# A state-space mixer with an expert layer: output projection and routing in one pipeline over token blocks

### What is the reference?

```python
def layer(x):                                   # x: (16, 256, 256)
    p = layernorm(x) @ W_in.T                   # val 512, gate 512, B, C (32 heads x 128 each), dt 32
    val = silu(causal_conv4(val) + conv_b)
    Y = chunked_scan(val, B, C, softplus(dt + dt_bias), A_log, D)    # per head, over time
    x = x + (Y * silu(gate)) @ W_out.T
    z = layernorm(x)
    logits = z @ gate_w.T                       # (16, 256, 8)
    topw, sel = top_k(logits, 2)
    topw = softmax(topw, axis=1)                # over the 256 tokens of a sequence, for each of the two ranks
    for e in range(8):                          # c[t]: weight of expert e for token t, 0 if not selected
        h = silu(z @ w_up.T + 2 * z @ up_A[e].T @ up_B[e].T) * (z @ w_gate.T + 2 * z @ gate_A[e].T @ gate_B[e].T)
        mixed += c * h
        lora += 2 * (c * h) @ down_A[e].T @ down_B[e].T
    return x + mixed @ w_down.T + lora
```

### What was edited?

The output stage and routing become one stage, `stage_back`, unrolled over 11 steps. At step s TensorE computes the gate of block s, projects block s-1, transposes block s-2 and computes and transposes the logits of block s-3. Moments are taken a block at a time. The gate of block 0 is computed inside the heads' stage, into four banks that stay allocated across stages, and the gate's weights are split there a few units before the end. y is stored in the layout that the gate's block is read in: two transfers a block rather than eight. The experts' weights are loaded and split at set steps. Routing is done in two parts: blocks 0 and 1 inside the pipeline, blocks 2 to 7 inside the first steps of the experts' stage. Block 0's split tokens, masks and shares stay in or are loaded into SBUF before the experts' stage begins. Some of the experts' buffers lie in space that the earlier stage used.

The diff, cut: the removed bodies of `stage_mixer_out` and `stage_route` and the declarations are left out.

```diff
--- before.py
+++ after.py
@@ -112,6 +112,7 @@
...
+        ps_o, ps_t = keep["banks"][0:2], keep["banks"][2]
+        ps_v = [[keep["banks"][3], sc.bank("ps_v01")], [sc.bank("ps_v10"), sc.bank("ps_v11")]]
...
+        SPLIT_GATE = (UNITS - 15, UNITS - 13)
...
             def store(i):
-                first = i // NBLK * SEQS + 2 * (i % NBLK)
+                g, q = i // NBLK, i % NBLK
                 for a in range(GH // PH):
                     h = 2 * i + a
                     sp.wait_ge(y_evac, h + 1)
-                    sp.dma_start(d["y"][first:first + 2, a * PCH:(a + 1) * PCH, :].rearrange("s c l -> c s l"),
-                                 yst[h % 4][:].rearrange("c (s l) -> c s l", s=2)).then_inc(y_out[h % 4], 16)
+                    row = g % 2 * GCH + a * PCH
+                    sp.dma_start(d["y"][q, row:row + PCH, g // 2, :], yst[h % 4][:]).then_inc(y_out[h % 4], 16)
...
@@ -620,6 +623,19 @@
...
+            def first_gate(ct):
...
+                if ct == 0:
+                    pe.wait_ge(wgate.lo_done, KT)
+                    pe.wait_ge(cumT_done, CPS * CH)
+                if ct == 2:
+                    pe.wait_ge(bl_done, 2 * UNITS)
+                bank = keep["banks"][ct]
+                for kt in range(KT):
+                    three_passes(pe, bank[:], wg_h[:, kt, ct * P:(ct + 1) * P], wg_l[:, kt, ct * P:(ct + 1) * P],
+                                 xh[:, kt, 0:BLK], xl[:, kt, 0:BLK], kt == 0, kt == KT - 1)
...
+                if t == UNITS:
+                    first_gate(0)
                 if 1 <= t <= UNITS:
                     scores_and_values(t - 1, t - 3 if t >= 3 else None)
+                if t == UNITS:
+                    first_gate(1)
                 if t > UNITS:
                     values(t - 3)
+                if t == UNITS + 1:
+                    first_gate(2)
+            first_gate(3)
...
@@ -774,6 +797,10 @@
                         copy_rows(SEQS - 4 + t)
                     if g + 1 < GROUPS and to_split(q, j) is not None:
                         split_weights(g + 1, to_split(q, j))
+                    if t in SPLIT_GATE:
+                        kt = SPLIT_GATE.index(t)
+                        act.wait_ge(wgate.loaded[0], 16)
+                        act.activation(wg_h[:, kt, :], wgate.raws[0][:, kt, :], ACT.Copy).then_inc(wgate.hi_done, 1)
...
-            wgate.split_hi(act)
...
+                    if t in SPLIT_GATE:
+                        kt = SPLIT_GATE.index(t)
+                        v.wait_ge(wgate.hi_done, kt + 1)
+                        v.tensor_tensor(wg_l[:, kt, :], wgate.raws[0][:, kt, :], f32(wg_h[:, kt, :]), ALU.subtract
+                                        ).then_inc(wgate.lo_done, 1)
...
-            wgate.split_lo(v)
...
@@ -991,404 +1021,525 @@
...
+class Routing:
+    PARTS = ((0, 2), (2, NBLK))
+    def __init__(self, sc, place):
...
+        a, b = self.PARTS[p]
+        return range(a // 2, b // 2)
+    def find(self, v, p, r):
+        a, b = self.PARTS[p]
+        on = slice(a * TPB, b * TPB)
+        tiles = (b - a) * TPB
+        wide = [P, tiles, E]
+        best, lg, cand, step = self.best_of[:, on], self.lg[:, on, :], self.cand[:, 0:tiles, :], self.step
+        done = 9 * p + 5 * r
+        if r == 1:
+            v.scalar_tensor_tensor(lg, self.hot[:, on, 0, :], -3.0e38, lg, ALU.mult, ALU.add).then_inc(step, 1)
+            v.wait_ge(step, done)
+        v.tensor_reduce(best, lg, AX_X, ALU.max).then_inc(step, 1)
+        v.wait_ge(step, done + 1)
+        v.tensor_copy(self.top[p][:, :, r, :].rearrange("p c s -> p s c"), best.rearrange("p (s c) -> p s c", c=CPS)
+                      ).then_inc(self.top_done, 1)
+        v.tensor_tensor(cand, lg, best.unsqueeze(2).broadcast_to(wide), ALU.is_equal).then_inc(step, 1)
+        v.wait_ge(step, done + 2)
+        v.tensor_tensor(cand, cand, self.rank.unsqueeze(1).broadcast_to(wide), ALU.mult).then_inc(step, 1)
+        v.wait_ge(step, done + 3)
+        v.wait_ge(self.top_done, 2 * p + r + 1)
+        v.tensor_reduce(best, cand, AX_X, ALU.max).then_inc(step, 1)
+        v.wait_ge(step, done + 4)
+        v.tensor_tensor(self.hot[:, on, r, :], cand, best.unsqueeze(2).broadcast_to(wide), ALU.is_equal
+                        ).then_inc(self.hot_done, 1)
+        v.wait_ge(self.hot_done, 2 * p + r + 1)
...
+        LOADS = {1: (("au", "ag", "wu"), out_w, 1), 2: (("bu", "bg"), route_w, 1), 4: (("wg",), expert_w, 2),
+                 5: (("da", "db"), expert_w, 5), 6: (("wd",), expert_w, 6)}
+        SPLITS = {3: ("bu", "bg"), 4: ("au", "ag", "wu"), 5: ("wg",), 7: ("da", "wd"), 8: ("db",)}
...
         @block.sync
...
+            for s in range(LASTSTEP):
+                if live(s + 1):
                     for half in range(2):
...
+                        load_y(s + 1, half)
+                if s == 0:
+                    load_x(1)
+                if live(s - 2):
+                    m = s - 2
+                    sp.wait_ge(x_done, 2 * (m + 1))
+                    sp.dma_start(d["x1"][:, m * TPB:(m + 1) * TPB, :], x_sb[m % 2][:]).then_inc(x1_out[m % 2], 16)
+                    if live(s):
+                        load_x(s)
+                if s in LOADS:
+                    labels, last, count = LOADS[s]
+                    sp.wait_ge(last.lo_done, count)
+                    for label in labels:
+                        expert_w.load(sp, label)
+                if 0 < s - 3 < NBLK:
+                    m = s - 3
+                    sp.wait_ge(hi_done, m + 1)
+                    sp.dma_start(d["x2h"][m], f32(x2h[place(m)][:])).then_inc(x2_out[(m - 1) % 2], 16)
+                    sp.wait_ge(lo_done, m + 1)
+                    sp.dma_start(d["x2l"][m], f32(x2l[place(m)][:])).then_inc(x2_out[(m - 1) % 2], 16)
+                if s == 7:
+                    routing.store(sp, d, 0)
+                if s == 8:
+                    sp.wait_ge(routing.out, routing.stored(0))
+                    for r in range(2):
+                        sp.dma_start(msk0[:, r, :], d["hot"][r * E:(r + 1) * E, 0:BLK].unsqueeze(1)
+                                     .broadcast_to([E, R, BLK])).then_inc(first_in, 16)
+                    sp.dma_start(wbc0[:], d["soft"][:, 0:BLK].partition_broadcast(P)).then_inc(first_in, 16)
+            sp.wait_ge(first_in, 48)
+            for k in range(2):
...
         @block.tensor
...
+            def gate(n):
+                cols = slice(n * BLK, (n + 1) * BLK)
+                for ct in range(CT):
+                    pe.wait_ge(sg_done, ct + 1 if n == 1 and ct < 2 else CT * n + ct - 1)
+                    for kt in range(KT):
+                        last = three_passes(pe, ps_g[ct % 2][:], wg_h[:, kt, ct * P:(ct + 1) * P],
+                                            wg_l[:, kt, ct * P:(ct + 1) * P], xh[:, kt, cols], xl[:, kt, cols],
+                                            kt == 0, kt == KT - 1)
+                    last.then_inc(g_done, 1)
+            def project_out(m):
+                k = m % 2
+                if m == 0:
+                    pe.wait_ge(out_w.lo_done, 1)
+                    pe.wait_ge(sg_done, CT)
+                pe.wait_ge(ul_done, CT * (m + 1))
+                for b in range(2):
+                    at_least(pe, x_done, 2 * (m - 1) + b + 1)
+                    for q in (2 * b, 2 * b + 1):
+                        tok = slice(q * P, (q + 1) * P)
+                        for ct in range(CT):
+                            last = three_passes(pe, ps_o[b][:, (q % 2) * DM:(q % 2 + 1) * DM],
+                                                u_h[k][:, ct, tok], u_l[k][:, ct, tok],
+                                                wo_h[:, ct, :], wo_l[:, ct, :], ct == 0, ct == CT - 1)
+                    last.then_inc(o_done, 1)
+            def turn(m):
+                if m == 0:
+                    pe.wait_ge(routing.small_in, 32)
+                pe.wait_ge(xn_ready, m + 1)
+                at_least(pe, lo_done, m)
+                for kt in range(KT):
+                    for q in range(TPB):
+                        last = pe.transpose(ps_t[kt][:, q * P:(q + 1) * P], xn[:, q, kt * P:(kt + 1) * P], ident)
+                last.then_inc(tr_done, 1)
+            def logits(m):
+                if m == 0:
+                    pe.wait_ge(route_w.lo_done, 1)
+                pe.wait_ge(lo_done, m + 1)
+                at_least(pe, lT_done, m)
+                i = place(m)
+                for kt in range(KT):
+                    last = three_passes(pe, ps_l[:], wr_h[:, kt, :], wr_l[:, kt, :], x2h[i][:, kt, :], x2l[i][:, kt, :],
+                                        kt == 0, kt == KT - 1)
+                last.then_inc(l_done, 1)
+            def turn_logits(m):
+                pe.wait_ge(lT_done, m + 1)
+                at_least(pe, lg_done, m)
+                if m == 3:
+                    pe.wait_ge(routing.soft_exp, 1)
+                    pe.wait_ge(routing.hot_copied, 1)
```

(199 more changed lines are left out.)

459 lines of the change are left out of this document (181 added, 278 removed).

### Where does the old version spend its time?

The page is one execution under the profiler, slowest core; times in us unless marked ns, Lnnn a source line. Parts: engine busy times, 40 slices in busy tenths (PEclk is TensorE's granted clock), DMA queues, the critical chain, the costliest instruction groups (busy, mean ns, idle before and its releaser), DMA issues. The chain is left out here.

```text
span 1927.0 us, 34150 instructions
## 1 busy us (share of the span) xinstructions
PE 1826.6 (95%) x11718; PEld 1613.8 (84%) x11718; DVE 1461.2 (76%) x2462; ACT 1131.2 (59%) x2013; POOL 1389.5 (72%) x1862
## 2 busy tenths in 40 slices
PE   5879999999999999999999999997975899999998
PEld 5867888888888888888888888886974688888887
DVE  7877887887888888788788888875565477777777
ACT  5966666666666666666666666665424333433333
POOL 4877888888888888888888888884533466655665
PEclk9989999999999999999999999999987899999999
DMA  5455244334333435334334343333645311112210
GB/s 164 171 165 143 67 101 97 78 88 87 88 75 100 88 65 112 75 77 110 65 89 98 76 90 67 87 65 83 188 151 208 108 58 54 59 54 60 66 44 22
DMA packets 139518, 180.43 MB, mean 94 GB/s; under 512 B 44608, under 2 KB 84832, under 8 KB 139360
## 3 DMA queue, kind: packets, MB, share of 16 engines
q1 hardware_dynamic: 139360, 178.42, 36.1%
HBM read 135.62 MB, written 42.76 MB: 93 GB/s over the span
## 5 line engine op out<-in xcount | busy, mean ns | idle before, releaser
L437 POOL TENSOR_SCALAR hd_dec<-hd_cum,hd_cumT 128x256 f32<-128x256 f32 (+1 forms) x1024 | 422.8, 432 | 186.0 <-DVE hd_ps_dt L939 182.9
L443 POOL TENSOR_TENSOR hd_dec<-hd_dec,hd_mask 128x512 f32<-128x512 f32 x256 | 331.1, 1293 | 21.3
L781 ACT ACTIVATE hd_m_h<-hd_ps_v 128x384 fp32r<-128x384 f32 x256 | 126.0, 492 | 339.4 <-DVE hd_ps_v L939 335.8
L552 PE MATMUL hd_ps_v<-hd_bc 128*128 128x128 f32 (+1 forms) x1536 | 284.0, 262 | 2.1 <-DVE hd_m_l L947 2.0
L552 PE MATMUL hd_ps_dt<-hd_bc 128*128 128x128 f32 (+1 forms) x1536 | 283.2, 262 | 0.0
L929 DVE TENSOR_TENSOR hd_bc<-hd_ps_v,hd_bc 128x512 fp32r<-128x512 f32 x256 | 177.1, 692 | 139.9 <-ACT hd_bc L768 139.9
L552 PEld LDWEIGHTS hd_ps_v<-hd_bc 128*128 128x128 f32 x1536 | 249.3, 190 | 13.2 <-issue 3.4
L569 PE MATMUL hd_ps_v<-hd_m_h,hd_vp 128*64 128x256 f32 (+1 forms) x1024 | 257.0, 251 | 1.5 <-DVE hd_m_l L947 1.5
L1734 POOL TENSOR_TENSOR ffn_ch_f<-ffn_ch_f,ffn_wbc 128x512 f32<-128x512 f32 (+1 forms) x96 | 158.0, 1646 | 132.3 <-DVE ffn_ch_f L1803 126.3
L552 PEld LDWEIGHTS hd_ps_dt<-hd_bc 128*128 128x128 f32 x1536 | 246.8, 190 | 0.0
L567 PE MATMUL hd_ps_v<-hd_m_l,hd_vp 128*32 128x256 f32 (+1 forms) x1024 | 235.1, 251 | 0.0
(11 more groups left out here) (262 smaller groups left out, 4770.3 us busy)
## 6 DMA issues: line engine op xcount, KB each, us to landing
hd_cum<-cum_scratch SPq DMA_DIRECT2D x64, 1024.0 KB, 8.8
hd_w_raw<-w_bc SPq DMA_DIRECT2D x32, 256.0 KB, 7.6
vT_scratch<-hd_vs SPq DMA_DIRECT2D x16, 512.0 KB, 2.9
val_scratch<-hd_vtok SPq DMA_DIRECT2D x16, 512.0 KB, 2.7
hd_vst<-val_scratch SPq DMA_DIRECT2D x128, 64.0 KB, 8.2
hd_vT<-vT_scratch SPq DMA_DIRECT2D x64, 128.0 KB, 6.5
y_scratch<-hd_yst SPq DMA_DIRECT2D x128, 64.0 KB, 2.5
out_yb<-y_scratch SPq DMA_DIRECT2D x64, 128.0 KB, 2.9
```

The source lines that it names most:

```text
L437: last = pool.tensor_scalar(dec[t % 3][:, s, c * SEQ:c * SEQ + w], cum[k][:, j, s * SEQ + c * P:(s + 1) * SEQ], ncumT[:, tile, g * GH + j: ...
L443: pool.tensor_tensor(tri, tri, mask[:].unsqueeze(1).unsqueeze(1).broadcast_to([P, 2, 2, P]), ALU.add).then_inc(msk_done, 1)
L552: return pe.matmul(ps_c[s][:, c * SEQ:c * SEQ + SEQ - c * P], bc[t % 2][:, keys, 0, own], bc[t % 2][:, queries, 1, seen], start=c == 1 and ...
```

### What were the times without the change?

| | us |
|---|---|
| median of three runs | 1928.65 |
| lowest and highest | 1923.53 and 1929.76 |
| the profiled execution's own time | 1928.84 |
| its span in the trace | 1927.0 |
| TensorE busy, matmuls | 1826.6 (95%) |
| VectorE busy | 1461.2 (76%) |
| ScalarE busy | 1131.2 (59%) |
| GpSimd busy | 1389.5 (72%) |

### Faster or slower?

The edit saved 1.1% of the run time.

| | us |
|---|---|
| changed kernel, median of four runs | 1904.31 |
| lowest and highest | 1902.53 and 1906.64 |
| kernel before, median of four runs, the first three as above | 1926.09 |
| ratio | 0.9891, 95% interval 0.9874 to 0.9907 |
| span of the profiled execution | 1902.9 |

The change saves 21.8 us by the medians and 24.1 us between the two profiled spans (1927.0 less 1902.9). The forecast was 34 us. The time lies inside the range of 1883 to 1908, near its upper end.

The account below looks back on a forecast made before the run. Bound by TensorE in the output stage and by waits elsewhere between heads and experts; experts 38 us earlier, less 4 us for routing's second part inside them, net 34 us: 1895 us, range 1883 to 1908.

Parts of the forecast that it names:

- 38 us that the prediction gave to the experts' start: End of routing: the experts start at 1459, 38 us earlier, with block 0's tokens, masks and shares already in place.
- The first projection 6 us earlier: Front of the new stage: gate 0 in the heads' drain and y loaded at once put the first projection at 1343.
- the 5.5 us of TensorE work saved: Drain of the heads: block 0's gate, 24 products and about 5.5 us, moves there.
- 81 us of projecting plus 18 us of routing plus 3 us of allowance: Pipeline: projections and gates 81 us, routing about 3 us a block for six blocks, 3 us for late engines; end 1445.
- the way to a slower kernel: Pipeline: in-order queues wait for the slowest engine, 19 us a step rather than 14, about 1935 us; slower 0.03.
- 14 us from the last projection to the experts: Tail: the last block's moments, transposes, split, logits and the barrier take some 14 us, experts at 1459.
- 4 us off for the second part inside the experts: Experts' first steps: routing's second part, with two more table loads, takes 4 us off the gain.

### Why was the prediction right in its direction and its range, and too large?

Positions here are counted from a product of the heads (L552 before, L555 after) that stands at 1321.4 in both profiles, because executions differ by up to 3 us ahead of it; +24.5 means 24.5 us after it.

**Where the gain comes from.** Most of it is the end of routing taken off the path. Before, 17.7 us passed between the last logits and the experts' first product: finding the two best experts for all tokens, softmax, stores, a barrier and the loads of block 0. In the changed kernel it is 0.5 us. With only blocks 2 to 7's part of this put back ahead of the experts, the kernel took 1912.92 us instead of 1904.31, and the gap was 11.8 us. So about 11.3 us of the 24.1 between the profiled executions are finding, softmax and stores laid under the experts, and 0.9 of them were given back in the experts. Some 5.9 us more (17.7 less 11.8) go with block 0's tokens and masks being in place and with the shorter operations of a part of the blocks; that share was read from the traces and not run alone. The rest of the change (the gate in the drain, and moments, transposes and logits under the projections) had some 21 of the 38 us that the prediction gave to the experts' start, taking 17.2 off for the end of routing. It brought 5.6 us: 6.9 from the first projection to the last logits, less 1.3 lost ahead of it. The experts themselves gave 1.3, a balance of two larger amounts told below. These shares too are read from the traces.

**The first projection 6 us earlier: wrong.** It came 28.9 us after that product, against 27.6 before (1349.0 less 1321.4). Moving the gate into the heads' drain, the time in which the heads' last work runs out, costs time: with the gate alone put back the kernel took 1899.14 us, and its experts start 3.4 us earlier. The prediction counted the 5.5 us of TensorE work saved, but in the kernel before that work was not what the first projection waited for: TensorE was through with both gates and then idle for 3.88 us, until VectorE had split block 0. That split did come sooner, at +24.5 instead of +27.5, but then gate 1, the gate of block 1, was not done. Three things held it. The drain got 1.1 us longer. TensorE then stood for 5.8 us and got the low clock, 1.2 GHz: the granted clock was 0.59 from 1333 to 1341 and 0.62 from 1341 to 1350, and gate 1's products stood 0.43 us apart rather than 0.23. And ScalarE reads gate 1 late, behind block 0's chain through GpSimd, so that gate 1, which now has two banks and not four, stopped for 5.2 us. The gate in the old place did useful work while y was on its way, and brought the clock up: there the first 8 us have a granted clock of 0.72 and the rest up to the first projection 1.00. With only the first two SiLUs of gate 1 taken forward the first projection moved 2.2 us, and 8 us of projecting at 0.68 of the clock ate it: 1904.15 us. Four banks for gate 1 were not run.

**81 us of projecting plus 18 us of routing plus 3 us of allowance: the work was right, the allowance not.** From the first projecting product to the last it took 107.5 us (1350.3 to 1457.8) rather than 102. TensorE's busy time from 1350 to 1458 is 98.5 us, 99 in the forecast; its idle time is 9.5 us, 3 in the forecast. Of the idle time, 6.96 us are one wait, for the low part of block 5's tokens. The prediction named VectorE and GpSimd slowing each other only as the way to a slower kernel; a mild form of it came. While GpSimd split 1536 columns (3.48 us), two subtractions of VectorE took 4.52 us instead of 1.28. With that split held back by one wait the kernel took 1899.91 us and the wait fell to 3.72. That the work came out is helped by rounding: the prices read from the kernel before, three times 0.70 us for the transposes and six times 0.23 for the logit products, make 3.5 us of added work a block and not the forecast's 3; the changed kernel shows 3 (1.04, 0.60 and six times 0.23).

The stop beside GpSimd agrees with the Trainium skill, SBUF — State Buffer, section "SBUF: two separate sides": the port pair of VectorE and GpSimd is an exclusive lock, held for a whole instruction, and VectorE needs it for operations with two SBUF inputs. The trace also agrees on the operations that go free: the low part of the tokens, with one input in PSUM, took 1.28 us a pair both beside GpSimd's four products of 1384.8 to 1390.2 and without GpSimd at 1447.6. The first operation on 4 columns behind it, with two inputs in SBUF, took 0.99 us beside GpSimd.

```profile
1384.82 5.37 POOL L1437 TENSOR_TENSOR bk_yb<-bk_yb,bk_sg 128x512 f32<-128x512 f32 x4 [2.07 <-ACT bk_sg L1387]
...
1386.68 1.28 DVE L1488 TENSOR_TENSOR bk_x2l<-bk_ps_t,bk_x2h 128x512 fp32r<-128x512 f32 x2
1387.87 0.99 DVE L1475 TENSOR_TENSOR bk_st<-bk_st 128x4 f32<-128x4 f32 x1
```

**14 us from the last projection to the experts: too short by 2.9.** It took 16.9 us (1457.8 to 1474.7), at a granted clock of 0.69. The prediction counted the chain for the last block alone; it runs twice through low part, logits and transposes, for blocks 6 and 7, and partly at the low clock. With block 7 projected ahead of block 5's logits the projection ended 4.9 us earlier and the experts started only 1.6 us earlier: 2.2 us of the difference are block 5's logits, now behind the projection, and 1.1 a lower clock. So an earlier end of the projection reaches the experts only in part.

**4 us off for the second part inside the experts: too much, and a gain was left out.** With it outside, the experts took 427.2 us instead of 428.2, though they began at the low clock and lost 2.0 us by that; so its cost inside is about 2.9 us, an estimate from these two figures. Against it stands a gain that the prediction did not have. The experts' first 18 products took 8.5 us before, after a wait of 11.15 us and at the low clock, and 4.4 us in the changed kernel, where the clock had risen just ahead of them (the last four transposes took 0.66 us there, and 1.11 us where they ran at the low clock):

```profile
1506.07 0.51 PE L75 MATMUL ffn_ps_u<-ffn_am_h,m_xh 128*128 128x512 f32 x1 [1.49 <-DVE ffn_am_l L1758]
...
1479.12 0.50 PE L75 MATMUL ffn_ps_u<-ffn_am_h,m_xh 128*128 128x512 f32 x1
```

The first row is the kernel before, whose experts started at 1497.54, the second the changed kernel, whose experts started at 1474.73. That is 4.1 us less. Taking the 2.9 off leaves 1.2 us, against the 1.3 by which the experts as a whole got shorter.

The terms account for the miss in the experts' start: 7.3 us at the front, 5.5 in the middle and 2.9 in the tail make 15.7, and the experts started at 1474.7 where 1459 was forecast. The last term gave back 5.3 us (4 forecast as a loss, 1.3 measured as a gain). That the time fell inside the range is in part luck: two errors of opposite sign met, and with those 5.3 us on top the kernel would have taken 1909.6 us, above the range's 1908.

### What carries over to other kernels?

Price the end of a serial stage separately: the dependent small operations, stores, barrier and reload after the last block were worth 17.2 us here, and overlapping the blocks' own work 5.6. Before you move work out of a wait, look at what it does for that wait: here the gate was filling time in which y was loading anyway, and kept TensorE's clock up. In a pipeline on in-order queues, look for long two-input GpSimd operations that stand beside VectorE's critical ones; one wait in the right place recovered 3 us.

### What did the runs show of the hardware?

- A VectorE operation on 4 columns with two SBUF inputs took 3.39 us while GpSimd split 1536 columns (3.47 us), and 0.17 us with GpSimd idle: the cost of meeting GpSimd was the length of its instruction, not VectorE's own.
- Moving a wait can lower the clock of what follows: after a hole of 3.55 us TensorE projected at 0.68 for 8.4 us, where without a hole just ahead of it it had 1.00.
- TensorE's clock at the end of one stage is paid in the next: the experts' first 18 products took 4.4 us where they began at the full clock, 6.1 and 6.4 us in two traces in which the last transposes ahead of them had run at the low one, and 6.4 us after a hole of 6.15 us.
